# Causal attention of sixteen heads: heads in pairs on halves of the array, inverse sums spread by GpSimd, batches overlapped

**Profiler page.** The page is one execution under the profiler, slowest core; times in us unless marked ns, Lnnn a source line. Parts: engine busy times, 40 slices in busy tenths (PEclk is TensorE's granted clock), DMA queues, the critical chain, the costliest instruction groups (busy, mean ns, idle before and its releaser), DMA issues. The chain is left out here.

```text
span 2185.2 us, 34494 instructions
## 1 busy us (share of the span) xinstructions
PE 1560.0 (71%) x10750; PEld 1056.3 (48%) x10750; DVE 1194.1 (55%) x3653; ACT 797.8 (37%) x1992; POOL 452.0 (21%) x673
## 2 busy tenths in 40 slices
PE   4999969997572999999969998573454546733483
PEld 3777734444341777777734444342232344422352
DVE  3443458886423555555548887523555554358533
ACT  2443424443232666666624444232222212221222
POOL 1110021111473000000011111374111114411253
PEclk9999969987796999999968888697677658966597
DMA  5000030000112200000000000112000001100011
GB/s 166 5 5 5 2 104 5 5 5 19 32 52 75 77 2 2 2 2 2 2 8 5 5 5 0 41 52 61 10 5 5 5 10 38 48 20 5 27 35 53
DMA packets 54463, 55.01 MB, mean 25 GB/s; under 512 B 7800, under 2 KB 44672, under 8 KB 54272
## 3 DMA queue, kind: packets, MB, share of 16 engines
q1 hardware_dynamic: 46464, 37.98, 5.6%
q0 software_dynamic: 7936, 16.27, 2.6%
HBM read 30.96 MB, written 15.93 MB: 21 GB/s over the span
## 5 line engine op out<-in xcount | busy, mean ns | idle before, releaser
L453 POOL DMA_INDIRECT rows_y<-e_yb,e_p_index x124 | 122.2, 985 | 121.0 <-ACT e_yb L2053 78.6
L447 POOL DMA_INDIRECT e_xg<-rows_x,e_p_index x124 | 121.8, 982 | 115.1 <-DVE e_p_index L413 78.5
L1087 DVE RECIPROCAL lt_rden<-lt_psum_pv 128x256 f32<-128x256 f32 x64 | 112.5, 1758 | 29.7 <-PE lt_psum_pv L914 27.8
L1220 PE MATMUL e_psum_bank<-e_W,e_tT 128*128 x156 | 92.0, 673 | 44.4 <-ACT e_tT L1272 42.9
L2097 DVE TENSOR_SCALAR e_hT<-e_psum_bank,e_b 128x128 f32<-128x128 f32 x184 | 51.8, 344 | 118.7 <-PE e_psum_bank L1988 118.7
L1507 ACT ACTIVATE at_wts<-at_masked,at_nmax 128x128 f32<-128x128 f32 (+1 forms) x256 | 113.0, 444 | 4.1 <-DVE at_nmax L1556 3.2
L1322 DVE TENSOR_TENSOR e_hid<-e_silu,e_psum_bank 128x256 f32<-128x256 f32 x78 | 32.8, 421 | 147.8 <-ACT e_silu L1282 147.8
L1551 DVE COPY at_wtsT<-at_psum_bank 128x384 f32<-128x384 f32 x128 | 71.4, 558 | 73.8 <-ACT at_sizes L1499 55.1
L997 ACT ACTIVATE lt_wts<-lt_psum_unit 128x768 f32<-128x768 f32 x128 | 97.1, 809 | 25.9 <-PE lt_psum_unit L890 25.7
L882 PE MATMUL lt_psum_unit<-mask_q,ident_bf 128*128 128x384 bf16 x256 | 78.9, 398 | 28.9 <-DVE lt_mx L1071 21.7
L1071 DVE TENSOR_REDUCE lt_mx<-lt_psum_unit 128x2 f32<-128x512 f32 x128 | 87.0, 680 | 0.0
(11 more groups left out here) (412 smaller groups left out, 4142.9 us busy)
## 6 DMA issues: line engine op xcount, KB each, us to landing
e_y<-rows_y SPq DMA_DIRECT2D x24, 256.0 KB, 3.9
rows_x<-XN SPq DMA_DIRECT2D x1, 2496.0 KB, 14.2
lt_xin<-XN SPq DMA_DIRECT2D x18, 128.0 KB, 2.0
e_W<-in_L_ffn_w SPq DMA_DIRECT2D x2, 1024.0 KB, 7.0
rows_x<-e_tn SPq DMA_DIRECT2D x8, 256.0 KB, 2.3
e_W<-in_L_ffn_W SPq DMA_DIRECT2D x1, 2048.0 KB
rows_x<-e_xn SPq DMA_DIRECT2D x8, 256.0 KB, 2.3
e_xg<-rows_x,e_p_index POOLq DMA_INDIRECT x124, 2.5
```

What stands on the lines that cost most here:

```text
L447: self.nc.gpsimd.indirect_dma_start(self.xg[b % SLOTS][:], None, self.m.rows_x, at)\
L453: self.nc.gpsimd.indirect_dma_start(self.m.rows_y[0:self.places.K * ROWS_X, :], at, self.yb[b % STORES][:], None)\
L1087: done = steps.done(nc.vector.reciprocal(rden[:, g % 2, :], pv[g % 2][:, 1, :]))
L1220: nc.tensor.matmul(ps_h[b % 2][:], tT[b % 2][:], w13[:, bass.ds(expert[b] * 2, 2 * F0)], start=True, stop=True)\
```

**Timings so far.**

- time, median of 3 runs: 2189.63 us (2186.16 to 2190.89)
- profiled execution, its own time: 2187.25 us
- profiled execution, span: 2185.2 us
- TensorE busy: 1560.0 us, 71%
- VectorE busy: 1194.1 us, 55%
- ScalarE busy: 797.8 us, 37%
- GpSimd busy: 452.0 us, 21%
- attention, first turning of x to last output projection: about 703 to 1108 us of the span

**Computes.**

```python
B, S, D, H, DK = 8, 256, 128, 16, 64          # all float32
q, k, v = (split_heads(xn @ W + b) for W, b in ((Wq, bq), (Wk, bk), (Wv, bv)))
scores = einsum('bhqd,bhkd->bhqk', q, k) / sqrt(DK)
w = softmax(where(causal, abs(scores), -inf), axis=-1)
x = x + merge_heads(einsum('bhqk,bhkd->bhqd', w, v)) @ Wo + bo
```

**Modification.** Heads are worked on in pairs. The two heads' scores use partitions 0 to 63 and 64 to 127 of q and k, which are kept without zeros. For the values v is stationary and the turned weights move, and the two heads write partitions 0 to 63 and 64 to 127 of one bank, so that the outputs come out turned. GpSimd copies the inverse sums of four heads to 64 columns each, TensorE turns them, ScalarE copies them out, and VectorE multiplies the outputs by them. The projections and the first scores of batch i + 1, and its turning of x, stand in the program of batch i; the output projection of a batch follows the first scores of the next. What is written for batch "minus one" and what is computed for batch 8 goes unused. The diff, cut to its core:

```diff
-    def normalize(self, pool, i, m):
+    def normalize(self, pool, i, m, to=None):
         nc, steps = self.nc, self.pool_steps
         pool.wait_ge(*self.ready(i))
         wide = lambda column: column.unsqueeze(2).to_broadcast([P, self.tiles, D])
         xh = steps.done(nc.gpsimd.tensor_tensor(self.xh[:], self.xs[:], wide(self.mv[:, :, 0]), ALU.subtract))
         pool.wait_ge(*xh)
-        nc.gpsimd.tensor_tensor(m.XN[:, pair(i, self.tiles), :], self.xh[:], wide(self.rstd[:]), ALU.mult)\
+        to = m.XN if to is None else to
+        nc.gpsimd.tensor_tensor(to[:, pair(i, self.tiles), :], self.xh[:], wide(self.rstd[:]), ALU.mult)\
...
+        xT, qT, kT = sb("xT", [D, S]), sb("qT", [P, NP, S]), sb("kT", [P, NP, S])
-        kT = sb("kT", [P, H, S])
+        wide, inverse = sb("wide", [P, 2, TB, 4, DH]), sb("inverse", [P, 2, 512])
...
+            def spread(i):
+                for g in range(4):
+                    pool.wait_ge(*rtotal_ready(i, g + 1))
+                    if g >= 2:
+                        pool.wait_ge(*rows_done(i, g - 1))
+                    nc.gpsimd.tensor_tensor(idle[:, g:g + 1], m.eps[:, 0:1], m.minus_one[:, 0:1], ALU.mult)
+                    nc.gpsimd.tensor_copy(wide[:, g % 2], rtotal[:, :, 4 * g:4 * g + 4].unsqueeze(3).to_broadcast([P, TB, 4, DH]))\
+                      .then_inc(wide_ready.sem, 1)
             with pool.Fori(0, NB) as i:
-                fin.normalize(pool, i, m)
+                fin.normalize(pool, i, m, m.XN_behind)
+                spread(i)
+            fin.normalize(pool, NB, m, m.XN_behind)
...
+            def scores(i, n):
+                rows = [slice(h * DH, (h + 1) * DH) for h in range(2)]
+                to = [banks[2 * n % 4 + h] for h in range(2)]
+                for h in range(2):
+                    nc.tensor.matmul(to[h][:, 0:P], qT[rows[h], n, 0:P], kT[rows[h], n, 0:P], start=True, stop=True)
+                for h in range(2):
+                    last = nc.tensor.matmul(to[h][:, P:3 * P], qT[rows[h], n, P:S], kT[rows[h], n, :], start=True, stop=True)
+                last.then_inc(scores_done.sem, 1)
+            def turn(i, n):
+                pe.wait_ge(*wts_ready(i, n + 1))
+                pe.wait_ge(*(wtsT_ready(i, n) if n else v_ready(i, UNITS)))
+                for h in range(2):
                     for b in range(3):
+                        last = nc.tensor.transpose(turned[h][:, b * P:(b + 1) * P],
+                                                   wts[:, 2 * n % 4 + h, b * P:(b + 1) * P], m.ident)
+                last.then_inc(wtsT_done.sem, 1)
+            def values(i, n):
+                if n == 0:
+                    pe.wait_ge(*y_taken(i))
+                elif n % 2 == 0:
+                    pe.wait_ge(*oT_ready(i, n // 2))
+                pe.wait_ge(*wtsT_ready(i, n + 1))
+                at = n % 2 * S
+                for t, (src, to) in enumerate(((slice(0, S), slice(at, at + S)), (slice(S, S + P), slice(at + P, at + S)))):
+                    for h in range(2):
+                        c = (2 * n + h) * DH
+                        nc.tensor.matmul(ps_o[h * DH:(h + 1) * DH, to], v[:, t, c:c + DH], wtsT[:, 2 * n % 4 + h, src],
+                                         start=t == 0, stop=t == 1)
+            def totals(i, g):
+                pe.wait_ge(*wide_ready(i, g + 1))
+                if g:
+                    pe.wait_ge(*(xT_ready(i + 1) if g == 2 else rows_ready(i, g)))
+                for j in range(2):
+                    for t in range(TB):
+                        at = j * S + t * P
+                        last = nc.tensor.transpose(ps_r[:, at:at + P],
+                                                   wide[:, g % 2, t, 2 * j:2 * j + 2, :].rearrange("p h d -> p (h d)"), m.ident)
+                last.then_inc(rows_done.sem, 1)
+            def output(f):
+                pe.wait_ge(*oT_ready.before(f, 4))
                 for t in range(TB):
                     for p in range(NP):
+                        last = nc.tensor.matmul(ps_o[:, t * D:(t + 1) * D], oT[:, p, t * P:(t + 1) * P],
                                                 m.at_Wo[:, p, :], start=p == 0, stop=p == NP - 1)
                 last.then_inc(y_done.sem, 1)
+            turn_x(0)
+            pe.wait_ge(*xT_ready(0))
+            for n in range(2 * UNITS):
+                if n >= 4:
+                    pe.wait_ge(*kq_free(0, n - 3))
+                project(0, n)
+            for n in range(UNITS):
+                project_v(0, n)
+            pe.wait_ge(*kq_free(0, 2 * UNITS))
+            scores(0, 0)
+            pe.wait_ge(*cleared(0))
+            output(0)
+            with pe.Fori(0, NB) as i:
+                for n in range(NP):
+                    if n + 1 < NP:
+                        pe.wait_ge(*(scores_free(i, n) if n else kq_free(i, 2 * UNITS)))
+                        scores(i, n + 1)
+                    else:
+                        pe.wait_ge(*scores_free(i, NP - 1))
+                        project(i + 1, 0)
+                        project(i + 1, 1)
+                    if n == 6:
+                        pe.wait_ge(*rows_ready(i, 2))
+                        turn_x(i + 1)
+                    turn(i, n)
+                    if n:
+                        values(i, n - 1)
+                    if n and n % 2 == 0:
+                        totals(i, n // 2 - 1)
+                pe.wait_ge(*scores_free(i, NP))
+                project(i + 1, 2)
+                project(i + 1, 3)
+                values(i, NP - 1)
+                totals(i, 3)
+                for n in range(4, 8):
+                    pe.wait_ge(*kq_free(i + 1, n - 3))
+                    project(i + 1, n)
+                project_v(i + 1, 0)
+                project_v(i + 1, 1)
+                pe.wait_ge(*kq_free(i + 1, 2 * UNITS))
+                scores(i + 1, 0)
+                output(i + 1)
+                project_v(i + 1, 2)
+                project_v(i + 1, 3)
...
+            def size(i, n):
+                act.wait_ge(*scores_done(i, n + 1))
+                if n >= 2:
+                    act.wait_ge(*max_ready(i, n - 1))
+                for h in range(2):
+                    last = nc.scalar.activation(sizes[:, 2 * n % 4 + h, :], banks[2 * n % 4 + h][:, 0:3 * P], ACT.Abs)
+                last.then_inc(scores_free.sem, 1)
+            def weights(i, n):
+                act.wait_ge(*max_ready(i, n + 1))
+                if n >= 2:
+                    act.wait_ge(*wtsT_done(i, n - 1))
+                for h in range(2):
+                    for t, part in enumerate((slice(0, P), slice(P, 3 * P))):
+                        last = nc.scalar.activation(wts[:, 2 * n % 4 + h, part], masked[:, 2 * n % 4 + h, part], ACT.Exp,
+                                                    bias=nmax[:, t, 2 * n + h:2 * n + h + 1], scale=-1.0,
+                                                    accum_out=total[:, t, 2 * n + h:2 * n + h + 1])
+                last.then_inc(wts_ready.sem, 1)
+            def inverse_rows(i, g):
+                act.wait_ge(*rows_done(i, g + 1))
+                if g >= 2:
+                    act.wait_ge(*oT_ready(i, g - 1))
+                nc.scalar.copy(inverse[:, g % 2, :], ps_r[:]).then_inc(rows_ready.sem, 1)
+            prime(act, oT_ready)
+            turn_x(0)
+            for n in range(2 * UNITS):
+                projected(0, n)
             with act.Fori(0, NB) as i:
+                for n in range(NP):
+                    size(i, n)
+                    if n >= 1:
+                        weights(i, n - 1)
+                    if n % 2 == 1 and n >= 3:
+                        inverse_rows(i, (n - 3) // 2)
+                    if n == 6:
+                        turn_x(i + 1)
+                projected(i + 1, 0)
+                projected(i + 1, 1)
+                weights(i, NP - 1)
+                for n in range(2, 2 * UNITS):
+                    projected(i + 1, n)
+                    if n == 3:
+                        inverse_rows(i, 3)
...
+            def maxima(i, n):
+                dve.wait_ge(*scores_free(i, n + 1))
+                if n >= 2:
+                    dve.wait_ge(*wts_ready(i, n - 1))
+                nc.vector.tensor_copy(spare[:, n:n + 1], m.ident[:, 0:1])
+                for h in range(2):
+                    for t, part in enumerate((slice(0, P), slice(P, 3 * P))):
+                        last = nc.vector.tensor_tensor_reduce(masked[:, 2 * n % 4 + h, part], sizes[:, 2 * n % 4 + h, part],
+                                                              m.mask_rows[:, part], -1.0, -NEG, ALU.add, ALU.min,
+                                                              nmax[:, t, 2 * n + h:2 * n + h + 1])
+                last.then_inc(max_ready.sem, 1)
+            def turned_weights(i, n):
+                dve.wait_ge(*wtsT_done(i, n + 1))
+                for h in range(2):
```

(208 more changed lines are left out.)

**Outcome.** New time over old: 1.0856, so slower.

The changed kernel takes 2372.52 us (median of 4 runs, 2371.96 to 2378.7) where the kernel before took 2187.89 us in the same rounds: 1.0856 times as long, 95% interval 1.0842 to 1.0870. The profiled execution spans 2370.5 us, 185.3 more than before.

A forecast was written before the change was run, and what follows sets the result against it. ScalarE was taken to bound the pairs, TensorE the stretch between batches: 28 plus 20.7 us, a period of 48.5 against 50.0. The 12 us gained less about 15 of overlap cost gave a 3 us loss: 2193 us, range 2162 to 2222.

The forecast's parts named there:

- The side: Whole kernel: slower by over 0.2% at chance 0.44, faster by over 0.2% at 0.41, within 0.2% at 0.15.
- a loss of 3 us: Whole kernel: 12 us gained over the batches against about 15 us added by the overlap.
- Heads on halves of the array save TensorE work: Attention, per pair: scores 0.67 us instead of 1.42, values 0.67 instead of 1.22; 10 us of TensorE per batch.
- ScalarE takes over at 2.6 to 2.7 us per pair: Attention: ScalarE becomes the limit, needing about 1.35 us per head, 2.6 to 2.7 per pair.
- a wait for a projection: Attention, between the first and last weights of a batch: a projection wait of 4 us.
- 28 us from the first weights of a batch to the last: Attention, each batch: ScalarE's pace, waits for inverse sums and a projection wait come to 28 us.
- the forecast gain of 12 us over the eight batches: Attention: new period 48.5 us against 50.0, so 8 x 1.5 = 12 us gained.
- The waits for the inverse sums: Attention, three pairs per batch: ScalarE waits about 2 us, the copy takes 0.5; 7.5 us a batch.
- From the last weights of a batch to the next first ones: Attention, between batches: TensorE works mostly alone, some 17 us, with maxima and weights behind; 20.7 us in all.
- The prologue and the batch that does not exist: Attention: overlap adds a prologue and, in the last pass, projections for an unused batch, together about 15 us.
- The strongest case for the other side: Attention: queued work covers the waits for inverse rows, the period is 46 us, the kernel ends at 2172 us.

**Why the prediction was wrong.**

The forecast was 2193 us with a range of 2162 to 2222 and slightly more chance of slower than of faster; the kernel takes 2372.5 us. The side came out as forecast, the size did not: a loss of 3 us against one of 185. The side was luck: at 0.44 against 0.41 it was nearly a coin toss, and the loss came from a mechanism that the forecast did not have.

The main cause is a ring that the order of TensorE's program closes. In the trace its matmuls start in the order of its program, and the change put the scores of a pair behind the turning of the weights two pairs earlier. Each pair then costs turning, values, scores, sizes and weights one after another: 6.6 us. Moving only the scores one pair ahead, with all the work kept, brought the kernel from 2372.5 to 2246.0 us; the granted clock of the stage rose with it, from 0.78 to 0.90. At full clock, held by useless matmuls in TensorE's waits, the same move brought it from 2282.8 to 2211.0.

- **Heads on halves of the array save TensorE work.** The forecast said that the two heads would run at once, 0.67 us for the scores of a pair instead of 1.42 and 0.67 for the values instead of 1.22. At full clock they take 0.75 and 0.81. The mechanism held. That the remainder is the cost of going from one division of the array to another was not tested; the Trainium skill (TensorEngine Tiling (Array Packing), Key Properties) says that changing the mode drains the engine. These rows agree in direction, 0.75 and 0.81 where four column groups of another stage had come to 0.67, but they do not isolate it.
- **The failed step: ScalarE takes over at 2.6 to 2.7 us per pair.** From this, with the copies of inverse sums and a wait for a projection, the forecast made 28 us from the first weights of a batch to the last. It held the list of ScalarE's work against its pace and took the scores as always ready, without following what TensorE must pass before it issues them. Measured from the first to the last turning: 49.8 us in the changed kernel (799.02 to 848.82 us of its trace), 30.8 once the scores stood one pair ahead and TensorE's waits were filled with useless matmuls. The pace of 2.6 exists, 2.55 us between two pairs with the scores ahead, but only where that ring is open. The sum of this term was off too: seven steps of 2.65 us between eight pairs, 7.5 for the copies and 4 for the projection are about 30, not 28, and 2 us more per batch would have turned the forecast gain of 12 us over the eight batches into a loss of 4.
- **The clock was left out.** The forecast has no term for it; before, it stood at 1.00. In the changed kernel TensorE waits 2.7 us per pair, the granted clock of the stage falls to 0.78 (between the two levels of 1.2 and 2.4 GHz), and where it is at the lower level turning and values take 1.47 and 1.48 us instead of 0.81 and 0.80. With useless matmuls in that wait the clock stayed at 1.00 and the kernel took 2282.8 us, 90 less. The Trainium skill (TensorE: Matmul & The Clock Gate, HAM oscillation) tells of a loop whose waits between groups of matmuls send the clock down each time round; the trace agrees in part: here the waits are for ScalarE in place of a DMA, after one of 2.71 us the granted clock was 0.51, and after one of 2.67 us it was 1.00. The clock is the second cause. At full clock the ring still costs 72 us (2282.8 against 2211.0 with the scores ahead as well), and most of the clock's loss hangs on the ring: holding the clock brought 90 us with the ring in place and 35 with it cut.
- **The waits for the inverse sums.** Forecast at 2 us each; in the changed kernel they are 3.1 (99.6 us in 32). With the useless matmuls in TensorE's waits alone, the ring in place and the clock at 1.00, they are 1.9 (62.0 us in 32), and with the scores ahead as well 2.0. So the size was right at full clock and too small for the kernel as it ran.
- **From the last weights of a batch to the next first ones**, forecast 20.7 us: 21.0 with the scores ahead and the waits filled, 22.6 in the changed kernel (776.43 to 799.02). Nearly right.
- **The prologue and the batch that does not exist**, forecast 15 us: the first sum with x comes 14 us late. Right.

The strongest case for the other side, waits for inverse sums covered by other work and 46 us a batch, did not come: ScalarE waits at every copy.

The account: 2372.5 us, less 126.5 for the scores ahead, less 35.0 for the clock that is then held, leaves 2211.0, which is 27 above the kernel before in those rounds (2184.0). That rest is, within 1 us, the prologue of 14 us and 8 x 1.8 us of longer batches (51.8 against 50.0). It was not broken down further by a run; by the trace ScalarE waits 63.2 us in it for inverse sums and 49.3 for scores, mostly those that stand behind the output projection.

**What to carry to other kernels.**

Before believing a bottleneck engine's pace, write the programs of all engines side by side and follow one item around: if the input of item n+2 stands in the queue behind a wait for the output of item n, and the engine that makes the outputs takes that input before it makes output n+1, the time per item is the round trip, whatever the work saved. Pairing the heads doubles what each step of such a round trip takes. Here the scores had been issued two heads ahead of the turning and are issued one pair ahead now: as many heads, but one item where there had been two. That the old distance was enough only because its steps were half as long is read from the programs and was not tested by itself. And a wait that returns in each round of TensorE's loop should be priced with the work behind it at the lower clock, too: here that was 0.66 us more for six turnings.

**What the runs showed of the hardware.**

- Eighteen useless float32 turnings in a wait of 2.7 us made the kernel 90 us faster, with the clock at 1.00 instead of 0.78. With them, waits of up to 1.0 us remained before the turning and the granted clock of the stage was 1.00.
- Two heads with 64 partitions each, float32, on two halves of the rows writing two banks, take 0.75 us for what took 1.42 with zeros in the other half; on two halves of the columns writing one bank, 0.81 against 1.22.
- GpSimd's copy of 128x512 spread elements took 0.61 us (L1395, 19.6 us in 32 copies), and the trace of the changed kernel shows no engine waiting for one.
